# Node stage of a graph network: the projection products of a block and their bias, joined into one 256-column product and a 16-bit bias product

### What is the reference?

```python
row, col = (edge_index[0], edge_index[1])
msg_in = jnp.concatenate([x[row], x[col], edge_attr], axis=-1)
h = msg_in @ W + b                      # W: 384 x 128
mu = jnp.mean(h, axis=-1, keepdims=True)
var = jnp.mean(jnp.square(h - mu), axis=-1, keepdims=True)
h = (h - mu) * jax.lax.rsqrt(var + LN_EPS) * gamma + beta
msg = jax.nn.relu(h)
out = jax.ops.segment_sum(msg, row, num_segments=x.shape[0])
```

### Which lines change?

The two products of a block against `wc[:, 0]` and `wc[:, 1]` become one product of 256 columns. The bias is no product of one row in 32 bits for each block any more: for every pair of blocks (and for the seventh alone) one 16-bit product with a matrix of ones writes it into the first half of each block's 256 words, and the 256-column product adds onto it. `bias2` holds the bias in three 16-bit parts in its first three rows and zeros below; `b2c` is loaded into all partitions for that, and VectorE makes `bias2` with eight operations among the preparations.

```diff
-        b2c = sb("b2c", [1, D])
+        b2c = sb("b2c", [P, D])
+        bias2 = sb("bias2", [P, D], BF16)
+        wc_flat = wc[:, :, :].rearrange("p n f -> p (n f)")
...
-            (b2c[:, :], t["L2_gnn_b"].rearrange("(o f) -> o f", o=1)),
+            (b2c[:, :], t["L2_gnn_b"].partition_broadcast(P)),
...
                             if kind == 2:
                                 at = j * 2 * D
-                                pe.matmul(res[:, at:at + D], lhsT=feat, rhs=wc[:, 0, :], start=True, stop=False)
-                                pe.matmul(res[:, at:at + D], lhsT=ones[0:1, :], rhs=b2c[:, :], start=False, stop=True)
-                                m = pe.matmul(res[:, at + D:at + 2 * D], lhsT=feat, rhs=wc[:, 1, :], start=True, stop=True)
+                                if j % 2 == 0:
+                                    w = min(2, BSTEP - j)
+                                    pe.matmul(res[:, at:at + w * 2 * D].rearrange("p (b f) -> p b f", f=2 * D)[:, :, 0:D], lhsT=ones_h[:, :],
+                                              rhs=bias2[:, :].unsqueeze(1).to_broadcast([P, w, D]), start=True, stop=False, skip_group_check=True)
+                                m = pe.matmul(res[:, at:at + 2 * D], lhsT=feat, rhs=wc_flat[:, 0:2 * D], start=False, stop=True, skip_group_check=True)
...
+            pe.wait_ge(own.bias, 3)
             node_pe(n2, 2)
...
-            prep(dve.tensor_reduce(small[0:1, 3:4], b2c[:, :], mybir.AxisListType.X, ALU.add))
+            prep(dve.tensor_reduce(small[:, 3:4], b2c[:, :], mybir.AxisListType.X, ALU.add))
...
+            dve.wait_ge(own.bias, 2)
+            part2, rest2 = [b[:, 0:D] for b in bias_part], bias_rest[:, 0:D]
+            c(dve.tensor_copy(part2[0], b2c[:, :]))
+            c(dve.tensor_tensor(rest2, b2c[:, :], part2[0], ALU.subtract))
+            c(dve.tensor_copy(part2[1], rest2))
+            c(dve.tensor_tensor(rest2, rest2, part2[1], ALU.subtract))
+            c(dve.tensor_copy(part2[2], rest2))
+            c(dve.tensor_scalar(part2[0], part2[0], bias_sel[:, 0:1], None, ALU.mult))
+            c(dve.scalar_tensor_tensor(out=part2[0], in0=part2[1], scalar=bias_sel[:, 1:2], in1=part2[0], op0=ALU.mult, op1=ALU.add))
+            dve.scalar_tensor_tensor(out=bias2[:, :], in0=part2[2], scalar=bias_sel[:, 2:3], in1=part2[0], op0=ALU.mult, op1=ALU.add).then_inc(own.bias, 1)
```

More of the change, by code:

```diff
@@ L1485, in _ @@
             prep.post(dve.tensor_reduce(small[:, 0:3], wc[:, :, :], mybir.AxisListType.X, ALU.add))
-            prep(dve.tensor_reduce(small[0:1, 3:4], b2c[:, :], mybir.AxisListType.X, ALU.add))
+            prep(dve.tensor_reduce(small[:, 3:4], b2c[:, :], mybir.AxisListType.X, ALU.add))
             prep(dve.tensor_scalar(small[:, 4:7], small[:, 0:3], 1.0 / D, None, ALU.mult))
-            prep(dve.tensor_scalar(small[0:1, 7:8], small[0:1, 3:4], 1.0 / D, None, ALU.mult))
+            prep(dve.tensor_scalar(small[:, 7:8], small[:, 3:4], 1.0 / D, None, ALU.mult))
             for n in range(3):
                 dve.tensor_scalar(wc[:, n, :], wc[:, n, :], small[:, 4 + n:5 + n], None, ALU.subtract)
-            prep(dve.tensor_scalar(b2c[:, :], b2c[:, :], small[0:1, 7:8], None, ALU.subtract))
+            prep(dve.tensor_scalar(b2c[:, :], b2c[:, :], small[:, 7:8], None, ALU.subtract))
             dve.wait_ge(s_prep_mm, 2)
```

### What did one profiled run look like?

How to read it: one execution, slowest core, us unless ns; L and a number is a source line. 1 busy time by engine, 2 the same in 40 slices (tenths; PEclk the granted TensorE clock), 3 DMA queues, 4 the chain that set the end, 5 groups by cost and what they waited for, 6 DMA issues and landing times.

```text
span 15095.4 us, 185623 instructions
## 1 busy us (share of the span) xinstructions
PE 5825.8 (39%) x43035; PEld 4810.4 (32%) x43140; DVE 6332.0 (42%) x22208; ACT 2070.9 (14%) x8809; POOL 10253.4 (68%) x10600
## 2 busy tenths in 40 slices
PE   7101003555644111112521111157888884444442
PEld 3000002333333000002421111136787884444442
DVE  9101104667754000002611111125777775665666
ACT  0000000000002111110000000014566662000000
POOL 4777777777773777775077777725777773777774
PEclk9555555768755555555555555558999996555555
DMA  4444448111123111112311111134555555333334
GB/s 109 127 126 139 126 140 68 52 50 52 52 52 59 46 46 46 46 46 60 85 22 19 19 19 19 19 41 109 127 130 129 130 130 98 80 80 80 80 80 81
DMA packets 1400727, 1138.35 MB, mean 75 GB/s; under 512 B 445658, under 2 KB 1261153, under 8 KB 1400001
## 3 DMA queue, kind: packets, MB, share of 16 engines
q0 software_dynamic: 335264, 554.74, 16.9%
q1 hardware_dynamic: 1049351, 567.53, 16.1%
q10 hardware_dynamic: 15778, 12.82, 0.3%
HBM read 871.70 MB, written 262.57 MB: 75 GB/s over the span
## 4 chain that ended last, share of the span: by engine, by line
POOL 55%; issue 19%; PE 5%; DVE 3%; DMA 2%; ACT 1%; DVEq 0%; SPq 0%; ACTq 0%; POOLq 0%
POOL work L792 44%; POOL rows_b L807 11%; DVE work L1836 1%; PE ps L1231 1%; PE ps L1275 0%; PE ps L1274 0%; PE ps L1349 0%; DMA work<-edges_a 0%; DVE work L1804 0%; PE ps L1273 0%; PE ps L1351 0%; PE ps L1350 0%; DMA work<-q_tab,pay_a 0%; DVE work L1750 0%; PE ps L1200 0%
## 5 line engine op out<-in xcount | busy, mean ns | idle before, releaser
L792 POOL DMA_INDIRECT work<-q_tab,pay_a x1760 | 1696.8, 964 | 917.2 <-issue 532.5
L792 POOL DMA_INDIRECT work<-h_tab,pay_a x1760 | 1670.9, 949 | 738.1 <-issue 536.1
L792 POOL DMA_INDIRECT work<-z_tab,work x1760 | 1769.2, 1005 | 539.2 <-issue 535.4
L792 POOL DMA_INDIRECT work<-in_x_dram,pay_a x1760 | 1717.4, 976 | 545.5 <-issue 535.7
L807 POOL DMA_INDIRECT rows_b<-work,big x1760 | 1687.1, 959 | 540.1 <-issue 536.4
L760 POOL DMA_INDIRECT edges_a<-work x1660 | 1624.6, 979 | 566.4 <-issue 508.3
L1572 DVE TENSOR_TENSOR big<-big,ps 128x128 f32 (+1 forms) x5280 | 1497.5, 284 | 967.6 <-PE ps L1098 564.5
L1817 DVE TENSOR_SCALAR work<-work,iota_p 128x512 bf16<-128x512 bf16 (+1 forms) x1320 | 559.2, 424 | 2423.9 <-PE ps L1211 1991.4
L1575 DVE TENSOR_TENSOR work<-iota,work 128x512 bf16<-128x512 f32 (+1 forms) x880 | 606.4, 689 | 2034.7 <-PE ps L1245 2034.7
L1098 PE MATMUL ps<-work 128*128 128x128 f32 x3520 | 760.0, 383 | 1682.2 <-DMA work<-in_x_dram,pay_a 1355.3
L1387 PE MATMUL ps<-work 128*128 128x129 f32 x3520 | 916.8, 441 | 1243.0 <-DVE work L1564 1239.0
(11 more groups left out here) (332 smaller groups left out, 12147.9 us busy)
## 6 DMA issues: line engine op xcount, KB each, us to landing
work<-lo_rows SPq DMA_DIRECT2D x1320, 128.0 KB
work<-edges_a SPq DMA_DIRECT2D x440, 256.0 KB
work<-in_edge_attr_dram SPq DMA_DIRECT2D x166, 640.0 KB
rows_b<-work SPq DMA_DIRECT2D x80, 550.0 KB
work<-rows_b SPq DMA_DIRECT2D x110, 400.0 KB, 3.2
work<-in_x_dram,pay_a POOLq DMA_INDIRECT x1760
rows_b<-work,big POOLq DMA_INDIRECT x1760
work<-z_tab,work POOLq DMA_INDIRECT x1760
```

What stands on the lines that cost most here:

```text
L792: pool.indirect_dma_start(out=ring[:, at:at + width], out_offset=None, in_=table, in_offset=bass.IndirectOffsetOnAxis(ap=pay[:, e, 1:2], a ...
```

### How fast was the old version?

| | value |
|---|---|
| median of 3 runs | 15107.23 us |
| lowest, highest | 15099.97, 15110.89 us |
| the profiled execution's own time | 15097.36 us |
| its span | 15095.4 us |
| granted TensorE clock, mean over the span | 0.622 |
| PE busy | 5825.8 us (39%) |
| DVE busy | 6332.0 us (42%) |
| ACT busy | 2070.9 us (14%) |
| POOL busy | 10253.4 us (68%) |
| chain that ended last | POOL 55%, issue 19%, PE 5%, DVE 3%, DMA 2%, ACT 1% |

### What happened to the run time?

The edit saved 0.61% of the run time.

| | before | after |
|---|---|---|
| median | 15103.6 us (4 runs) | 15004.46 us (4 runs) |
| lowest, highest | 15090.97, 15110.89 us | 14990.34, 15023.0 us |
| span of the profiled execution | 15095.4 us | 14988.4 us |
| PE busy | 5825.8 us | 5718.5 us |
| PEld busy | 4810.4 us | 4715.8 us |

The ratio of after to before is 0.9939, with a 95% interval from 0.9927 to 0.9951: 99 us, or 0.61%, faster. The two profiled executions stand 107.0 us apart.

What follows compares the result with a forecast made beforehand. The prediction took TensorE's products to bound the third layer's node stage: 7.2 us a step in place of 13.7, 91 us less over 14 steps. It forecast 15016 us, 8 times in 10 between 14996 and 15046.

Steps and rivals of the forecast that it cites:

- What bounds the stage: Third layer's node stage: ScalarE's table copy waits 13.75 us for TensorE's products in each of 14 steps, holding the next norm.
- Which part pays: Node products: the one-row bias costs 1.0 us of a block's 1.87, its stream plus about 0.29 us each row change.
- joining the two matrices: Node products of a block: one 256-column product takes twice 0.43 us, so joining saves next to nothing.
- The size of a step: Node stage step: 0.4 us start, 6.05 us products and 0.75 us bias give 7.2 us in place of 13.7.
- The bubble between 16-bit and 32-bit products: Node stage, smaller miss: 8 changes a step at 0.29 us give back 32 us, ending at 15048 us.
- The step that failed: Node stage sum: 6.5 us less a step, over 14 steps 91 us.
- The other side: Message stage behind: clock one tenth lower over about four 377 us slices gives back some 150 us, near 15165 us.

### Why was the prediction right, and what it missed?

**What bounds the stage.** The forecast was that each of the 14 steps hangs on TensorE's products, since ScalarE waits 13.7 us for them and frees the next step's norm. That held: the stage is 111.9 us shorter, the waits for these products are 109.7 us shorter, those for the transposes ahead of them, at the higher clock, 2.2 us (56.0 against 53.8), and everything behind the stage keeps its length (2432.8 against 2432.3 us, then 2373.1 us in both). The eight added VectorE operations ran from 444 to 447 us, ahead of 732.83 us in which VectorE waited for TensorE, and cost nothing that the traces show.

**Which part pays.** It was said that the one-row bias costs 1.0 us of a block's 1.87: 0.43 us of its own and 0.29 us at each change between one row of the array and 128, and that joining the two matrices saves next to nothing. With the joined product alone the kernel took 15131.32 us against 15131.0 of the kernel before on the same chip. With the 16-bit bias alone it took 15015.17 us. With nothing changed but the rows of the 32-bit bias product, 128 in place of one, each product took 0.43 us at 1.2 GHz and the kernel took 15044.75 us, 86 us less. **The main cause of the 99 us is thus the one-row bias product that is gone, by its columns, by the two changes of rows around it, and by the low clock that went with it.** As an estimate from the rows, the columns are 98 x 0.43 us less 14 x 0.75 us for the new bias products, 32 us; the changes of rows are 2 x 98 x 0.29 = 57 us; the clock is some 20 us; together 109 of the 111.9 us of the stage. The Trainium skill, "TensorEngine Tiling (Array Packing)", section "Key Properties", states that "Changing tiling mode (not just tile) drains the TensorE". The gap of 0.29 us on each side of the one-row product would agree if a product of one row counts as another mode; no run here shows that, or the drain itself. What the trace does show is that the gap is as long as the weight load behind it (below).

**The size of a step.** The forecast was 7.2 us from the first product to ScalarE's copy at the unchanged clock, in place of 13.7. The rows at 1.2 GHz give 7.1 us: 0.40 + 3 x 1.71 + 2 x 0.21 + 0.11 + 0.86 = 6.9 us, and 0.2 us until the copy. The 16-bit bias product of a pair took 0.21 us, as estimated. The bubble between 16-bit and 32-bit products, feared at 32 us, does not exist.

**The step that failed.** The prediction counted every step at the old clock: "a step needs 7.2 us in place of 13.7: 6.5 us less, and over 14 steps 91 us". The wait was 5.75 us in the mean, since TensorE's granted clock in the stage rose from 0.51 to 0.71: in three of the 14 steps the wait was only 3.89 to 3.91 us. That is 14 x 1.4 = 20 us that no term held; 91 + 20 = 111 us is close to the 111.9 us that the stage lost in the trace. The median moved by 99 us; the 12 us between are within the spread of the runs (20 us before, 33 us after), and in the profiled pair 5.4 us of the gain were given back ahead of the stage, where nothing had been changed. The measured 15004.46 us is 12 us below the point forecast of 15016 us and inside the range of 14996 to 15046 us. Part of that is luck: the missing term and the spread of the runs partly cancelled, and 15103.6 us less the whole 111.9 us of the stage would have been 14992 us, below the range.

**Why the clock rose.** Giving the bias product 128 rows in place of one, with the number of products and columns kept, took the clock in the stage from 0.51 to 0.76; joining the products while keeping the one-row bias left it at 0.51. So the one-row products hold it down. Whether they do so by the 127 rows that they leave idle or by the gaps around them stays open: both go together in every run, and with four 16-bit bias products of three rows a step the clock was not held down (0.67).

**The other side.** The feared loss, a lower clock in the edge stage behind, did not come: that stage and the node stage after it together kept their 2432 us, with a clock of 0.98 over the edge stage in both.

### What carries over to other kernels?

A product of one row of weights costs the stream of its columns, as one of 128 rows does, and a gap at each change to and from full rows (0.29 us here at 1.2 GHz, 98 products in the stage). Where it stands between full products, widen its operand to all 128 rows with zeros, or write the bias of several blocks with one cheap 16-bit product ahead. Before joining two products of the same weights, see in the chain whether the second one costs more than its columns; here it did not (0.43 + 0.43 us against 0.86).

### What did the runs show that was not expected?

TensorE can be busy without a break and not be granted its full clock. The chain of the kernel before, in its second step (L1273 and L1275 are the node products, L1274 the one-row bias), shows the clock fall amid the work:

```profile
10031.67 0.22 PE ps L1273 x2
10031.89 0.41 PE ps L1274 x2
10032.30 0.42 PE ps L1275 x2
10032.72 0.34 PE ps L1273 x2
10033.07 0.72 PE ps L1274 x2
```

and the window ahead of the fall has the full clock:

```profile
10030.30:10032.50 2.20, 2.15 (x12) 1.67 (x13) 0.56 (x5) 0.00 (x0) 0.00 (x0) 1.00 0.96 288
```

The products of this step began at 10030.35 us at 2.4 GHz, where a product took 0.22 us or, at a change of rows, 0.41; from about 10032.8 us on the same products took 0.43 and 0.72 us, with no idle time in between, and it stayed so for the rest of the step. What made it fall at that moment no run here shows. In the kernel that differs by 128 rows in the 32-bit bias product the clock goes the other way in 13 of the 14 steps, in one of them from 0.51 to 1.00. The Trainium skill, "TensorE: Matmul & The Clock Gate", section "What's actually happening", puts it that the default state is throttled and activity releases the throttle. That turn upward agrees (0.51, then 1.00 after products without a break); the kernel before does not, if a busy engine is taken for activity, as it stood at 0.50 through 11 us of products.

At 2.4 GHz the change of rows costs less: the one-row product took 0.41 us where full ones took 0.22, so 0.19 us against 0.29 at 1.2 GHz.

The gap at a change of rows is as long as the weight load behind it. The timeline of the kernel before, at 1.2 GHz (PEld is TensorE loading weights; in brackets, how long it stood idle ahead of that):

```profile
10112.26 0.55 PEld L1273 LDWEIGHTS ps<-wc,work 128*128 128x128 f32 x2
10112.47 0.64 PE L1273 MATMUL ps<-wc,work 128*128 128x128 f32 x2
10113.03 0.50 PEld L1274 LDWEIGHTS ps<-b2c,ones 1*128 1x128 f32 x2 [0.23 <-issue]
10113.03 0.79 PE L1274 MATMUL ps<-b2c,ones 1*128 1x128 f32 x2
```

Between two products of 128 rows (L1275, then L1273) the load starts 0.21 us ahead of its own product, while the one before still runs. At the change to one row it starts only together with its product, and at the change back as well. The first load after a change took 0.28 us to one row and 0.29 us back, where the gap is 0.29; at 2.4 GHz it took 0.18 us, where the gap is 0.19; and the 16-bit weights of three rows took 0.10 us, where the gap is 0.11. So the price looks like one weight load that the product ahead no longer hides, an inference from these lengths; no run changed the load alone. It also fits that a saved load between full products, as in the joined product, was worth nothing.
